# Two key-row buffers, two query banks, and the weight splits of the feed-forward part moved between engines

**Profile.** One profiled execution on the slowest core, in us unless ns is written; L12 is line 12 of the kernel. 1 busy time (PEld: TensorE's weight loads), 2 busy tenths in 40 slices (PEclk: granted clock), 3 DMA queues, 4 the chain that ended last, 5 costly groups with the idle time before them and its releaser, 6 DMA issues.

```text
span 1858.4 us, 42208 instructions
## 1 busy us (share of the span) xinstructions
PE 1628.6 (88%) x17032; PEld 1152.2 (62%) x17032; DVE 1693.8 (91%) x2672; ACT 1392.9 (75%) x1362; POOL 1424.3 (77%) x1153
## 2 busy tenths in 40 slices
PE   7997889889888888888888898888889888789998
PEld 6884666666566666655566666554555555467876
DVE  6769999999999999999999999999999999986665
ACT  2446899888988988889888988897888888732232
POOL 1432889889989899989898999898899899653232
PEclk9999999999999999999999999999999999899999
DMA  5677998899899998898998899789887987832221
GB/s 172 194 221 201 194 200 176 173 189 183 171 182 200 187 184 182 172 180 171 192 195 171 177 197 180 140 158 187 175 170 157 205 186 154 168 112 45 66 58 47
DMA packets 851533, 309.98 MB, mean 167 GB/s; under 512 B 784966, under 2 KB 813964, under 8 KB 851212
## 3 DMA queue, kind: packets, MB, share of 16 engines
q1 hardware_dynamic: 851340, 307.29, 80.7%
HBM read 74.26 MB, written 39.59 MB: 61 GB/s over the span
## 4 chain that ended last, share of the span: by engine, by line
DVE 48%; PE 19%; POOL 11%; issue 8%; DMA 7%; ACT 6%; SPq 1%; POOLq 0%; DVEq 0%; ACTq 0%
DVE S L1258 43%; POOL PT L1484 8%; DMA PP<-Pr 5%; PE PS L849 4%; ACT Pr L1056 4%; PE PS L716 3%; PE PK L655 2%; PE PK L886 2%; PE PS L684 2%; PE PK L657 1%; PE PO L657 1%; PE PO L655 1%; DMA XIT<-XI 1%; DVE MJ L1284 1%; PE PO L735 1%
## 5 line engine op out<-in xcount | busy, mean ns | idle before, releaser
L1258 DVE TENSOR_SCALAR_CACHE_REDUCE S<-PS,SQN 128x1536 f32<-128x1536 f32 (+1 forms) x768 | 1284.3, 1714 | 25.6 <-PE PS L716 20.6
L1484 POOL CAST PT<-PP 128x1536 uint16<-128x1536 uint8 (+1 forms) x800 | 1100.9, 1421 | 111.6 <-DMA PP<-Pr 108.8
L1056 ACT ACTIVATE Pr<-S,MS 128x5888 uint8<-128x5888 f32 x200 | 1041.3, 5206 | 170.6 <-DVE MJ L1284 137.9
L716 PE MATMUL PS<-KT,QT 96*128 96x512 bf16 (+1 forms) x2496 | 634.8, 373 | 134.8 <-DVE S L1258 121.5
L735 PEld LDWEIGHTS PO<-VI,PT 128*128 128x128 f16 x9200 | 338.9, 96 | 187.7 <-POOL PT L1484 20.2
L716 PEld LDWEIGHTS PS<-KT,QT 96*128 96x128 bf16 (+1 forms) x2496 | 198.5, 99 | 343.0 <-issue 132.6
L735 PE MATMUL PO<-VI,PT 128*128 128x32 bf16 x9200 | 356.2, 178 | 9.7 <-ACT AO L1010 7.6
L655 PE MATMUL PK<-WG,CT 128*128 128x128 f32 (+1 forms) x1288 | 212.6, 294 | 47.7 <-ACT VV L922 41.9
L657 PE MATMUL PK<-CT,WG 128*128 128x128 f32 (+1 forms) x1288 | 212.7, 294 | 5.6 <-DMA CT<-ctxt 5.6
L655 PEld LDWEIGHTS PK<-WG,CT 128*128 128x128 f32 (+1 forms) x1288 | 167.6, 192 | 54.7 <-issue 53.7
L657 PEld LDWEIGHTS PK<-CT,WG 128*128 128x128 f32 x1288 | 167.9, 193 | 7.3 <-issue 6.2
(11 more groups left out here) (151 smaller groups left out, 1562.6 us busy)
## 6 DMA issues: line engine op xcount, KB each, us to landing
CT<-ctxt SPq DMA_DIRECT2D x180, 256.0 KB, 3.2
k_rows<-KS SPq DMA_DIRECT2D x44, 512.0 KB, 4.1
q_rows<-QS SPq DMA_DIRECT2D x13, 512.0 KB, 4.4
W13F<-w13T SPq DMA_DIRECT2D x12, 352.0 KB, 3.6
PP<-Pr SPq DMA_TRANSPOSE x200, 5.9
XT<-x SPq DMA_DIRECT2D x12, 256.0 KB, 4.5
XR<-x SPq DMA_DIRECT2D x12, 256.0 KB, 3.4
base_rows<-XO SPq DMA_DIRECT2D x12, 256.0 KB, 3.4
```

The lines of the kernel that those rows point to most:

```text
L716: last = pe.matmul(PS[n % 2][p0:p0 + r, f:f + w], QT[h % 3][0:PARTS * HD, q0:q0 + r], KT[h % 3][0:PARTS * HD, c * CHUNK + f:c * CHUNK + f ...
L1056: act.activation(Pr[i % 2].rearrange("p t q b -> p t b q"), S[i % 2].rearrange("p (t b q) -> p t b q", b=2, q=P), ACT.Exp, bias=MS[:, i % ...
L1258: v.tensor_scalar(S[i % 2][:, c * CHUNK:c * CHUNK + CW[c]], PS[n % 2][:, 0:CW[c]], neg_step, None, ALU.mult, ALU.min, accum_out=MN[:, i % ...
L1484: gp.tensor_copy(PT[i % 2][:, 2 * t0:2 * t1, :].rearrange("p (t b) q -> p t b q", b=2), PP[i % 2][:, t0:t1, :].bitcast(U8).rearrange("p t ...
```

**Old kernel.**

| | before |
|---|---|
| median of 3 runs | 1861.66 us (1860.33 to 1862.62) |
| the profiled execution's own time | 1860.49 us |
| span of the profile | 1858.4 us |
| TensorE matmul busy | 1628.6 us (88%) |
| VectorE busy | 1693.8 us (91%) |
| ScalarE busy | 1392.9 us (75%) |
| GpSimd busy | 1424.3 us (77%) |

**Task.**

```python
def reference(x, ctx_2048, Wq, bq, Wkv, bkv, Wp, bp, w13, w2, norm_w):
    x = x + xattn(layernorm(x), ctx_2048, Wq, bq, Wkv, bkv, Wp, bp)
    x = x + ffn(layernorm(x), w13, w2, norm_w)
    return x

def xattn(x, cond, ...):            # x 1600 tokens x 512, cond 5776 keys x 512
    q = (x @ Wq + bq)  ;  k, v = split(cond @ Wkv + bkv)      # 16 heads of 32
    q = fq_sym(q * scale, per row)  ;  k = fq_sym(k, per row)  ;  v = fq_sym(v, per column)
    attn = softmax(q @ k.T)         # all 1600 tokens against all 5776 keys
    attn = fq_unsigned(attn)        # 0..255 steps of the row's maximum
    return (attn @ v) @ Wp + bp

def ffn(x, w13, w2, norm_w):        # hidden 1408
    x1, x3 = split(quant(x) @ w13.T)
    inner = rmsnorm(square(relu(x1)) * x3, norm_w)
    return quant(inner) @ w2.T
```

**Modification.** In the first pass the key rows go in turn into two buffers (later groups use the first alone), with one completion semaphore for even and one for odd batches; the queries go in turn into two banks of `PS[1]`. The high half of weight block 2 is made by GpSimd in four pieces, instead of by VectorE. The pieces of the second weight are cast by ScalarE within its first token tile. VectorE subtracts piece 0 in loop step 1 and piece 1 in loop step 2, both ahead of `hidden`; GpSimd subtracts piece 2 at the start of loop step 2.

```diff
+            KS.append(tmp("KSE", [NB, GH, P], BF16, early))
...
+        def key_rows(g, b):
+            return KS[0 if g else b % 2]
+        def keys_free(eng, g, b):
+            kb = g * NBT + b
+            for old in ([kb - 1] if g else []) + ([kb - 2] if kb >= 2 and g < 1 or b == 0 and g == 1 else []):
+                eng.wait_ge(M[f"s_kd{old % 2}"], 16 * (old // 2 + 1))
...
 # PE query(t)
-                if t:
-                    pe.wait_ge(M["s_qe"], t)
+                if t >= 2:
+                    pe.wait_ge(M["s_qe"], t - 1)
...
-                    last = pe.matmul(PS[1][:, 0:C], XNT[t % 2][:, c, :], WQ[:, c, :],
+                    last = pe.matmul(PS[1][:, t % 2 * C:(t % 2 + 1) * C], XNT[t % 2][:, c, :], WQ[:, c, :],
...
 # ACT k_high(g, b); GpSimd k_parts(g, b) alike
-                if kb:
-                    act.wait_ge(M["s_kd"], 16 * kb)
+                keys_free(act, g, b)
...
 # ACT, before its first work
+            act.wait_ge(M["s_kz"], 1)
...
 # ACT, feed-forward loop
                 if s == 1:
+                    split_w2(0)
                     values_out(NA - 1)
                 act.wait_ge(M["f_g"], t + 1)
                 act.activation(TG[0:n, :], G[0:n, :], ACT.Square, ...)
+                if s == 1:
+                    split_w2(1)
                 act.wait_ge(M["f_sd2"], t + 1)
                 act.activation(sc[0:n, t % DEEP, 4:5], sc[0:n, t % DEEP, 3:4], ACT.Sqrt)...
-                for n in [[], [0], [1, 2]][s] if s < 3 else []:
-                    split_w2(n)
+                if s == 1:
+                    split_w2(2)
...
 # DVE, after the main stage
-            v.wait_ge(M["f_w0"], 16 * WSP * 2)
-            v.wait_ge(M["f_hi"], 2)
-            v.tensor_scalar(halves(2)[0], halves(2)[2], 1.0, None, ALU.mult).then_inc(M["f_hi"], 1)
             quantise_tokens(0)
...
 # DVE, feed-forward loop
                     quantise_tokens(s)
+                if s < 3:
+                    split_w2(s - 1)
                 if 0 <= s - 3 and s != NT:
                     ffn_out(s - 3)
                 if s - 1 < NT:
                     hidden(s - 1)
-                for n in [[], [0], [1, 2]][s] if s < 3 else []:
-                    split_w2(n)
...
 # GpSimd
+            def high_w13(k, e):
+                cols = slice(e * 2 * FF // WSP, (e + 1) * 2 * FF // WSP)
+                high, _, full = [half[:, cols] for half in halves(k)]
+                if e == 0:
+                    gp.wait_ge(M["f_w0"], 16 * WSP * 2)
+                    gp.wait_ge(M["s_qk"], NC_ * NA)
+                    gp.wait_ge(M["f_hi"], k)
+                last = gp.tensor_scalar(high, full, 1.0, 0.0, ALU.mult, ALU.add)
+            def split_w2(n):
+                lo, hi = W2_SPLIT[n]
+                gp.wait_ge(M["f_hi"], NK + n + 1)
+                gp.wait_ge(M["f_lo"], NK)
+                gp.tensor_tensor(W2[:, lo:hi, 1, :], W2F[:, lo:hi], W2[:, lo:hi, 0, :].bitcast(F32),
+                                 ALU.subtract).then_inc(M["f_lo"], 1)
...
+            gp.memset(KS[1], 0.0).then_inc(M["s_kz"], 1)
...
+            todo += [(NA + 0.2 + 0.01 * e, high_w13, (2, e)) for e in range(WSP)]
...
             for s in range(1, NT + 2):
+                if s == 2:
+                    split_w2(2)
                 if 1 < s < NT:
                     widen_tokens(s)
```

More of the change, by code:

```diff
@@ L241, in build @@
         KE = tmp("KE", [NB, GC], F32)
-        KS = tmp("KS", [NB, GH, P], BF16)
+        KS = [tmp("KS", [NB, GH, P], BF16)]
         VV += [tmp(f"VV{b}", [NB * P], F32) for b in range(2, 5)]
@@ L324, in build @@
         PK = ctx.enter_context(nc.psum_tensor("PK", [P, C], F32))
-        names = """cst s_x0 s_x1 s_w s_sd s_xn s_tp s_tpe s_q s_qe s_qs s_qd0 s_qd1 s_wg s_wg1 s_bk s_b3 s_bv s_ku s_kve
-                   s_kr s_kn s_ki s_kc s_k6 s_k8 s_kh s_kd s_kl s_kp s_vr s_v8 s_vq s_vt s_vg s_vi s_wp s_q0 s_ao s_qk s_ev s_mx s_exp s_pad s_pvp s_pv s_pve s_rz
+        names = """cst s_kz s_x0 s_x1 s_w s_sd s_xn s_tp s_tpe s_q s_qe s_qs s_qd0 s_qd1 s_wg s_wg1 s_bk s_b3 s_bv s_ku s_kve
+                   s_kr s_kn s_ki s_kc s_k6 s_k8 s_kh s_kd0 s_kd1 s_kl s_kp s_vr s_v8 s_vq s_vt s_vg s_vi s_wp s_q0 s_ao s_qk s_ev s_mx s_exp s_pad s_pvp s_pv s_pve s_rz
                    s_nrm s_nr0 s_un s_ao0 s_ao1 s_dve s_act s_pool
@@ L391, in load_unit, with await_keys @@
                 sp.dma_start(CT[k % RING][:, :, 0:n], ctxl if u == NU - 1 else ctxt[u]).then_inc(s_ct[k % RING], 16)
+            def await_keys(kb):
+                sp.wait_ge(M["s_kd0"], 16 * (-(-kb // 2)))
+                if kb > 1:
+                    sp.wait_ge(M["s_kd1"], 16 * (kb // 2))
             def store_k(g, b):
@@ L399, in store_k @@
                 sp.dma_start(Kd[g, us[0] * P:(us[0] + full) * P].rearrange("(n p) h c -> p n (h c)", p=P),
-                             KS[:, 0:full].rearrange("p n h c -> p n (h c)")).then_inc(M["s_kd"], 16)
+                             key_rows(g, b)[:, 0:full].rearrange("p n h c -> p n (h c)")).then_inc(M[f"s_kd{kb % 2}"], 16)
                 if full < len(us):
-                    sp.dma_start(Kd[g, KEYS - ULAST:KEYS], KS[0:ULAST, full]).then_inc(M["s_kl"], 16)
+                    sp.dma_start(Kd[g, KEYS - ULAST:KEYS], key_rows(g, b)[0:ULAST, full]).then_inc(M["s_kl"], 16)
             def load_wg(g):
@@ L443, in load_head @@
                     batches = (c0 + w) // (NB * P) if piece < NC_ else NBT
-                    sp.wait_ge(M["s_kd"], 16 * (NBT * (h // GH) + batches))
+                    await_keys(NBT * (h // GH) + batches)
                     if piece == NC_:
@@ L944, in k_high @@
                     top = full[:, 0:n, :].bitcast(BF16).rearrange("p n (h d w) -> p n h d w", d=HD, w=2)[:, :, :, :, 1]
-                    last = act.activation(KS[:, 0:n, :, a * HD:(a + 1) * HD], top, ACT.Copy)
+                    last = act.activation(key_rows(g, b)[:, 0:n, :, a * HD:(a + 1) * HD], top, ACT.Copy)
                 last.then_inc(M["s_kh"], 1)
             act.wait_ge(M["cst"], 1)
+            act.wait_ge(M["s_kz"], 1)
             def x_sqrt(t):
@@ L1116, in _ @@
             link(v.memset(VF[:, (NU - 1) * P:KP], 0.0))
-            v.memset(KS, 0.0).then_inc(M["cst"], 1)
+            v.memset(KS[0], 0.0).then_inc(M["cst"], 1)
             v.wait_ge(M["cst"], 1)
@@ L1201, in query @@
                 qf = QF.rearrange("p h d -> p (h d)")
-                v.tensor_tensor(qf, PS[1][:, 0:C], BQ, ALU.add).then_inc(M["s_qe"], 1)
+                v.tensor_tensor(qf, PS[1][:, j * C:(j + 1) * C], BQ, ALU.add).then_inc(M["s_qe"], 1)
                 v.wait_ge(M["s_qe"], t + 1)
@@ L1297, in split_w2 @@
                 v.wait_ge(M["f_hi"], NK + n + 1)
-                v.wait_ge(M["f_lo"], NK + n)
+                v.wait_ge(M["f_lo"], NK)
                 v.tensor_tensor(W2[:, lo:hi, 1, :], W2F[:, lo:hi], W2[:, lo:hi, 0, :].bitcast(F32),
@@ L1416, in k_parts @@
                 gp.wait_ge(M["s_k8"], kb + 1)
-                if kb:
-                    gp.wait_ge(M["s_kd"], 16 * kb)
+                keys_free(gp, g, b)
                 if b == 0 and g:
                     gp.wait_ge(M["s_kl"], 16 * g)
-                gp.tensor_tensor(KS[:, 0:n, :, 2 * HD:3 * HD].rearrange("p n h d -> p (n h) d"), v3(KE), top(KE),
+                gp.tensor_tensor(key_rows(g, b)[:, 0:n, :, 2 * HD:3 * HD].rearrange("p n h d -> p (n h) d"), v3(KE), top(KE),
                                  ALU.subtract).then_inc(M["s_kp"], 1)
@@ L1498, in split_w13 @@
                     gp.tensor_tensor(low, full, high.bitcast(F32), ALU.subtract).then_inc(M["f_lo"], 1)
+            def high_w13(k, e):
[6 more added lines that the diff above has]
+                last = gp.tensor_scalar(high, full, 1.0, 0.0, ALU.mult, ALU.add)
+                if e < WSP - 1:
+                    link(last)
+                else:
+                    last.then_inc(M["f_hi"], 1)
+            def split_w2(n):
[4 more added lines that the diff above has]
+                                 ALU.subtract).then_inc(M["f_lo"], 1)
             gp.wait_ge(M["cst"], 1)
+            gp.memset(KS[1], 0.0).then_inc(M["s_kz"], 1)
+            gp.wait_ge(M["s_kz"], 1)
             for b in range(NBT + 1):
```

**After the run.** Run time stayed within half a per cent, down by 0.47%.

| | before | changed |
|---|---|---|
| median | 1861.91 us (1858.06 to 1862.62, 6 runs) | 1854.14 us (1849.42 to 1859.23, 6 runs) |
| ratio of the times | 1 | 0.9953, 95% interval 0.9933 to 0.9974 |
| profiled execution, its time and span | 1860.49 us, 1858.4 us | 1857.16 us, 1854.7 us |

A forecast was written before the change was run, and what follows sets the result against it. VectorE's back-to-back score evictions, some 1445 us, were taken as unchanged, with TensorE setting the first pass's pace. Savings of 2.0 + 0.5 + 4.4 = 6.9 us from 1861.7 gave about 1854.8 us, range 1851.0 to 1859.0.

The forecast's parts named there:

- 2.0 us in the first pass: First pass, where TensorE sets the pace: second key-row buffer and second query bank remove waits, about 2.0 us saved.
- 0.5 us at the hand-over to the feed-forward part: Hand-over: GpSimd takes VectorE's 1.63 us cast of weight block 2; of 1.6 us, 0.5 us counted.
- 4.4 us at its start: Feed-forward loop start: moved splits of the second weight shorten TensorE's waits, about 4.4 us saved.
- the whole wait of 2.18 us before the first down product: Feed-forward start: TensorE's 2.18 us wait for the last splits before its first down product goes whole.
- 2.2 us on token tile 2: Feed-forward start: of VectorE's 3.20 us split ahead of tile 2's statistics, 2.2 us counted, as GpSimd splits before widening.
- The forecast's way to a loss: GpSimd's split slows VectorE's, tile 2 4 us late, first gated product 2 us; about 1864 us; slower: 0.04.
- the later products wait for GpSimd's unpacking: Hand-over: products after TensorE's first wait for GpSimd's unpacking, which doesn't start sooner; 0.5 of 1.6 us counted.
- 1.54 us by the buffer: First pass: the second key-row buffer removes ScalarE's 1.86 us store wait and so TensorE's 1.54 us loss.
- 0.44 us by the bank: First pass, last four queries: the second bank removes only VectorE's 0.44 us wait for the last product.
- Between them VectorE evicts chunks back to back: Between the stretches, some 1445 us: VectorE evicts score chunks back to back, and the change leaves that loop alone.
- what is saved stays saved: From the feed-forward start to the drain: TensorE is busy without gaps, so earlier savings last to the end.

**Why the prediction came out as it did.**

The forecast was 1854.8 us, from three terms: 2.0 us in the first pass, 0.5 us at the hand-over to the feed-forward part, 4.4 us at its start. The measured median is 1854.14 us against 1861.91 us before. The direction and the size were right, the size in part by luck: by the traces two of the three terms were not as forecast, and the third was right in its sum alone.

Two instructions of VectorE divide the end of the kernel: its last row minimum of the main stage, and the first gated product, of the two hidden halves of token tile 0. The first down product is TensorE's first with the second weight. The tail goes from the last row minimum to the end.

**The main cause of the gain** is the start of the feed-forward loop: the second weight is split before it is needed. From the first gated product to the first down product the three kernels with the splits at the end of the loop steps took 28.21 to 28.23 us, and the four with the splits as in the change took 25.13, 25.33, 25.47 and 23.93 us: 2.7 to 4.3 us less; a fifth, with GpSimd's split a little later, took 24.10 us. Some of this was lost again at the hand-over just ahead of it: over five profiles with the splits moved the whole tail took 243.1 us on the mean, over three without 246.0 us, 2.9 us less. With the moved splits and the cast on GpSimd but the old first pass the tail was 2.2 us shorter; with the new buffers and banks alone it was not shorter. The second part of the gain is the first pass, about 2 us, below. This rests on the stretches of the traces. By the times of whole runs the moved splits alone gave 0.12% (interval -0.06% to 0.30%) and the buffers and banks alone 0.05% (-0.13% to 0.22%), and neither clears the noise.

**"At the feed-forward start about 4.4 us, of it the whole wait of 2.18 us before the first down product and 2.2 us on token tile 2."** This term was mis-sized; in the profiled pair it measured 3.1 us. The wait before the down product went whole, as forecast. The term that failed is the 2.2 us on tile 2, which measured 1.3 us (18.74 to 17.41 us from the first gated product to the tile's product). The forecast took GpSimd's split to cost only its own place in GpSimd's order. It also stopped VectorE: the scaling of tile 2 took 3.39 us beside GpSimd's subtraction of 3.44 us. With that subtraction moved behind GpSimd's widening of tile 2 the instruction took 0.49 us. The forecast's way to a loss had a collision of the two engines in it, but with VectorE's own split, which ran after GpSimd's had ended. The Trainium skill says of this sharing in "GPSIMD Engine Reference", section Key points: GpSimd shares its interfaces to SBUF with VectorE, in contention with VectorE's instructions in a two-port mode or with two SBUF inputs; the trace agrees that the two contend, 0.49 us against 3.39, and no run shows in which mode the instruction was.

But giving those 2.9 us back alone moved the tile's product by 0.2 us: in that run TensorE still waited 5.02 us instead of 5.20. Counted from the first gated product, the queue issued the tile's integers 1.8 us sooner (it sends the hidden integers and a base tile first), GpSimd began to widen them 1.4 us sooner, and the widening, now beside a VectorE instruction, took 1.87 us instead of 0.62. So the queue and this second meeting of the engines stood right behind the first. The product of tile 2 was also longer in the pair, 7.72 instead of 7.30 us up to the next one, at a mean granted clock of 0.64 instead of 0.71. The wait of 5.2 us ahead of it doesn't set that by itself: after the same wait it took 6.67 to 8.19 us in four profiles, at a clock of 0.78 to 0.62.

**"At the hand-over 0.5 of 1.6 us, since the later products wait for GpSimd's unpacking."** The term failed: the cast was no part of the path in most profiles. The first integers wait for SyncE's queue, which issues the transposing transfer of the scores ahead of them and is held by it for 8.4 to 8.9 us in six of the eight profiles (6.9 and 7.2 us in two), right behind a load of 1.4 MB of weights that took 8.3 to 8.8 us to land in those six (6.7 and 7.1 us). With VectorE free of the cast the integers were ready 1.3 us earlier and the queue sent them no sooner. Only behind a hold of 7.2 us, with the cast on VectorE, did the queue wait for the integers. The changed kernel's own profile gained 1.35 us from the last row minimum to the first gated product, as the queue happened to be free 1.7 us earlier.

In the other three with the cast on GpSimd this stretch took 25.7 to 26.8 us, in the four with it on VectorE 24.1 to 25.2 us. The traces show two parts of that. In all eight profiles VectorE's widening of the first tile lies beside an unpacking instruction of GpSimd and ends 0.3 us after it. With the cast on VectorE and the long hold it lay beside the first one and ended 4.5 to 4.6 us after the queue came free; with the cast gone the rest of VectorE's work was over sooner, and the widening met the second one, took 1.6 to 1.7 us instead of 0.8 to 1.0 us and ended after 5.3 us, 0.7 to 0.8 us later. The rest is TensorE's first product, which took 7.4 to 8.2 us in those three at a mean granted clock of 0.70 to 0.62, and 6.7 to 7.7 us in the four at 0.78 to 0.67; these ranges overlap, and no run ties the clock to the change.

**"In the first pass 1.54 us by the buffer and 0.44 us by the bank, 2.0 us."** The sum was right (from the ninth query's product to the first eviction of scores 1.8 to 1.9 us where TensorE's granted clock fell to 1.2 GHz on the way in both profiles, 2.0 to 2.1 us where it did in neither), but by luck, as two errors cancelled. The wait of 1.54 us did not go: in its place TensorE waited 0.95 to 1.27 us for a unit of keys whose load the queue issued behind a transposing load of 2.8 to 3.0 us, so that the buffer returned about 0.5 us there. With the loads ahead of that transposing load the wait was gone and the stretch another 1.2 to 1.5 us shorter. The buffer's other 1.1 us came from where the forecast had nothing: GpSimd finished its key work 2.8 us sooner and no longer lay beside the short instructions of VectorE's eleventh query, which took 0.17 us where they had taken 0.55 and 0.83. The second bank alone was worth 0.66 us.

**"Between them VectorE evicts chunks back to back and the change leaves that alone."** Right for the cause, but this stage makes the noise. Over the eight profiles it took from 1442.9 to 1448.9 us with no order by kernel, through steps in which TensorE also projects keys and values. One such step, windows of the kernel before and of the one with the split moved behind the widening (busy us by engine, PEclk before the last two):

```profile
882.38:889.88 7.50, 6.22 (x79) 4.55 (x79) 6.85 (x10) 7.34 (x9) 6.16 (x6) 1.00 0.91 182
```

```profile
880.09:890.54 10.45, 8.47 (x68) 5.84 (x69) 6.94 (x11) 7.56 (x9) 9.04 (x9) 0.67 0.86 183
```

The same step took 7.50 us at full clock and 10.45 us at a mean of two thirds of it. The forecast that what is saved stays saved after the first down product held: from there to the end it took 192.3 to 194.3 us with no order by kernel.

The stretches shown by the traces, about 2 us in the first pass and 2.9 us in the tail on the mean, come to about 5 us; the interval of the ratio is a gain of 4.8 to 12.5 us on 1861.9 us. Three more kernels that keep the buffers, the banks and the moved splits were 0.27% (the cast back on VectorE), 0.35% (GpSimd's subtraction later) and 0.49% (the key loads first, of which 1.2 to 1.5 us are their own) faster than the kernel before, 5.0 to 9.1 us. That the median shows 7.8 us is therefore in part not explained; with the main stage scattering over 6 us it may be chance, and none of the runs can tell. The forecast of 6.9 us lies between the two.

**What to carry to other kernels.**

Work moved to an idle GpSimd is not free when it holds up a VectorE instruction on the path (here 3.39 us instead of 0.49); look at what VectorE does in that very window, not at GpSimd's idle time. When one engine issues all transfers in order, ask of every wait that a change removes which transfer stands next in that queue: here such a transfer stood in the way of all three terms. And where runs scatter by more than the effect, compare stretches between the same two instructions over several profiles, and don't trust one pair: here one pair showed a gain of 5.1 us in the tail, and four other kernels with the splits moved 1.1 to 2.9 us.

**What the runs showed of the hardware.**

- One VectorE instruction of 128x512 took 0.49 us alone, 1.5 us beside GpSimd's unpacking and, in four profiles, 3.39 to 3.41 us beside one GpSimd subtraction of 1536 columns of 3.44 us; there it ended 0.3 us after GpSimd's instruction did. Another form, on 16 columns, took 0.17 us alone and 0.83 us beside GpSimd's work.
- It goes the other way too: GpSimd's widening of 128x512 took 0.62 us alone and 1.87 us beside a VectorE multiplication of two tensors of 128x1408.
- The issue of one transposing transfer held the queue for 3.45 us a step earlier and for 6.9 to 8.9 us right behind a load of 1.4 MB, the longer the later that load landed (6.7 to 8.8 us).
- The granted clock fell to 1.2 GHz for some us at different places in nearly the same program: the product of the twelfth query took 5.40 us with part of it at 1.2 GHz after TensorE had idled 2.1 us, and 3.70 us at full clock after the same idling in another kernel.
